# Cross-attention and feed-forward kernel: keys levelled over four quadrants by small loads, and another order of work in steps 0 and 1

**Profile.** One profiled execution on the slowest core, in us unless ns is written; L12 is line 12 of the kernel. 1 busy time (PEld: TensorE's weight loads), 2 busy tenths in 40 slices (PEclk: granted clock), 3 DMA queues, 4 the chain that ended last, 5 costly groups with the idle time before them and its releaser, 6 DMA issues.

```text
span 494.2 us, 13365 instructions
## 1 busy us (share of the span) xinstructions
PE 484.1 (98%) x5690; PEld 275.4 (56%) x5690; DVE 387.6 (78%) x624; ACT 303.4 (61%) x796; POOL 32.1 (7%) x92
## 2 busy tenths in 40 slices
PE   7999999999999999999999999999999999999997
PEld 4565464574736556473645647474655647364545
DVE  2798989879888969888896978888797777778623
ACT  3295668556684966667595766668486626456420
POOL 1100010101001010000101000000100000000000
PEclk9999999999999999999999999999999999999999
DMA  8996855918567391937649193855819284680000
GB/s 280 419 378 277 326 234 188 383 45 336 213 246 324 131 417 61 377 155 295 273 154 409 53 411 131 319 230 202 367 53 423 94 341 190 255 294 20 21 19 19
DMA packets 22336, 115.65 MB, mean 234 GB/s; under 512 B 3481, under 2 KB 3705, under 8 KB 9993
## 3 DMA queue, kind: packets, MB, share of 16 engines
q1 hardware_dynamic: 21776, 114.75, 59.8%
q10 hardware_dynamic: 502, 0.06, 0.1%
HBM read 111.13 MB, written 3.67 MB: 232 GB/s over the span
## 4 chain that ended last, share of the span: by engine, by line
PE 81%; DMA 8%; DVE 6%; ACT 2%; SPq 1%; issue 1%; DVEq 0%
PE attended L847 31%; PE scores L872 28%; PE bank_c L811 8%; DMA keys<-in_ctx 5%; DVE turned L505 3%; PE scores L832 2%; PE bank_a L882 2%; PE bank_a L881 2%; PE bank_a L885 2%; PE scores L902 2%; DMA x_norm<-in_x 2%; DMA keys<-in_L_xattn_Wq 2%; ACT probs L419 1%; DVE gmax L586 1%; PE bank_b L832 1%
## 5 line engine op out<-in xcount | busy, mean ns | idle before, releaser
L505 DVE STREAM_TRANSPOSE turned<-keys 128x768 f32<-128x768 f32 x244 | 219.4, 947 | 3.3 <-DMA keys<-in_ctx 2.3
L872 PE MATMUL scores<-turned,qT 32*56 32x384 f32 (+1 forms) x3072 | 171.0, 478 | 0.8 <-DVE turned L505 0.7
L847 PE MATMUL attended<-keys,probsT 125*56 125x512 f32 x768 | 168.2, 594 | 0.9 <-ACT probsT L378 0.9
L872 PE MATMUL scores<-turned,queries_of 32*56 32x384 f32 (+1 forms) x1024 | 162.2, 478 | 0.0
L378 ACT ACTIVATE probs<-probs 32x128 f32<-32x128 f32 (+1 forms) x240 | 72.1, 300 | 75.5 <-DVE probs L626 70.0
L872 PEld LDWEIGHTS scores<-turned,qT 32*56 32x56 f32 x3072 | 90.2, 124 | 50.3 <-issue 20.6
L847 PEld LDWEIGHTS attended<-keys,probsT 125*56 125x56 f32 x768 | 52.5, 130 | 104.4 <-issue 102.8
L378 ACT ACTIVATE qT<-queries_of 32x448 f32<-32x448 f32 (+2 forms) x182 | 95.6, 525 | 8.5 <-DVE queries_of L578 2.3
L872 PEld LDWEIGHTS scores<-turned,queries_of 32*56 32x56 f32 x1024 | 63.0, 124 | 26.3 <-issue 18.2
L419 ACT ACTIVATE probs<-scores,ebias 120x512 f32<-120x512 f32 x48 | 32.5, 685 | 52.1 <-DVE ebias L593 52.1
L378 ACT ACTIVATE xnT<-xn_turned 32x128 f32<-32x128 f32 (+1 forms) x192 | 56.4, 294 | 8.1 <-DVE xn_turned L548 3.6
(11 more groups left out here) (120 smaller groups left out, 339.7 us busy)
## 6 DMA issues: line engine op xcount, KB each, us to landing
keys<-in_ctx SPq DMA_DIRECT2D x95, 1024.0 KB, 8.6
x_norm<-in_x SPq DMA_DIRECT2D x32, 112.0 KB
x_res<-in_x SPq DMA_DIRECT2D x32, 112.0 KB
out<-x1n SPq DMA_DIRECT2D x30, 112.0 KB
keys<-in_ctx SPq DMA_DIRECT2D x1, 896.0 KB
keys<-in_L_xattn_Wk SPq DMA_DIRECT2D x1, 768.0 KB, 6.6
keys<-in_L_xattn_Wq SPq DMA_DIRECT2D x1, 768.0 KB, 8.5
probsT<-in_L_ffn_sign SPq DMA_DIRECT2D x2, 256.0 KB, 20.4
```

What stands on the lines that cost most here:

```text
L505: nc.vector.transpose(turned[:, j % SLOTS, :, :, :, :].rearrange("p g b k c -> p (g b k) c"), keys[par][:, :, :, :, QUAD * j:QUAD * (j + 1 ...
L847: mm = pe.matmul(attended[b * HALF:b * HALF + T, :], probsT[0:Q, k, b * HALF:b * HALF + T], keys[par][0:Q, g, b, k - KPG * g, :], start=(k ...
L872: mm = pe.matmul(columns[b * HALF:b * HALF + T, :, :, 0:n], q, turned[rows, j % SLOTS, :, b, :, 0:n], start=(j == 0), stop=(j == J - 1))
```

**Timings so far.**

- time, median of 3 runs: 496.21 us (495.55 to 497.02)
- the profiled execution: 495.8 us, span 494.2 us, granted clock 1.00
- TensorE matmuls busy: 484.1 us, 98%
- VectorE busy: 387.6 us, 78%
- ScalarE busy: 303.4 us, 61%
- chain that ended last: TensorE 81%, DMA 8%, VectorE 6%, ScalarE 2%
- of it attend / score matmuls: 31% / 28%
- DMA: 115.65 MB, 234 GB/s over the span

**Task.**

```python
def attend(text, features, Wq, bq, Wk, bk):
    Q = einsum('btx,dx->btd', text, Wq) + bq
    K = einsum('bpx,dx->bpd', features, Wk) + bk
    attn = softmax(einsum('btd,bpd->btp', Q, K) / sqrt(512), axis=-1)
    return einsum('btp,bpd->btd', attn, features)

def feed_forward(x, sign, scale):
    return einsum('bsi,io->bso', x, sign) * softplus(scale)

x = x + attend(layernorm(x), context, Wq, bq, Wk, bk)
out = x + feed_forward(layernorm(x), sign, scale)
```

**Modification.** From step 2 on each quadrant holds 375 keys. Nine keys of each batch and group that stood in quadrants 0 to 2 are loaded once more, after their large load has landed, into the three unused partitions of the fourth quadrant (six loads of 18 KB a step); the turns of a step wait for these. The score matmuls then have 375 columns in every quadrant, the unused score columns are filled with a very low number once, and transposes and attend take 128 rows in place of 125. In steps 0 and 1 the statistics and normalisation of x for steps 1 to 3 come at other places on VectorE, x for steps 1 and 2 is loaded from ScalarE's queue, and the first queries are spread in the order in which scores use them. The softmax bias takes one VectorE instruction in place of two.

```diff
+    COLS = GK // QUADS
+    assert Q * KT_N == S and KPG == C and GAPS == QUADS - 1 < KPG and COLS == KPG * QUAD - GAPS and T <= HALF and STEPS % 2 == 0 and 6 <= AHEAD <= SLOTS < J
...
+            def move_keys(p, g):
+                par = p % 2
+                sp.wait_ge(keys_loaded[par][g], (p // 2 + par) * 32 + (16 if is_last(p) and g == GROUPS - 1 else 0))
                 for b in range(2):
-                    sp.dma_start(dst[b * HALF:b * HALF + T, :], src[b]).then_inc(loaded, 16)
+                    at = p * (2 * S) + b * S + g * GK
+                    rows = ctx_rows[at:at + GK, :].rearrange("(q k) d -> q k d", k=KPG)[REST:REST + GAPS * QUAD, KPG - 1, :]
+                    sp.dma_start(keys[par][Q:128, g, b, 0:GAPS, :],
+                                 rows.rearrange("(i m) d -> i m d", m=QUAD)[:, 0:GAPS, :]).then_inc(keys_moved[par], 16)
...
-            sp.wait_ge(xn_ready, 1)
-            load_x(1, x_norm, x_norm_loaded)
...
             def step(p, par, half):
+                if not (is_first(p) or is_last(p, 0)) and p + 1 >= EVEN:
+                    move_keys(p + 1, 0)
                 if not is_first(p):
                     sp.wait_ge(x1_ready, p)
-                    load_x(p, x_res, x_res_loaded)
-                if p < 3:
+                    load_x(sp, p, x_res, x_res_loaded)
+                if p in (1, 2):
                     next_x(2 * p + 2)
+                if not (is_first(p) or is_last(p, 0)) and p + 1 >= EVEN:
+                    move_keys(p + 1, 1)
+                    move_keys(p + 1, 2)
...
+                for f in range(QUADS):
+                    for s in (1, 3):
+                        i = (f - s) % QUADS
...
-                copy(probsT[0:Q, KPG * g:KPG * (g + 1), :],
-                     bank[0:Q, 0:KPG * R].rearrange("q (k r) -> q k r", r=R)).then_inc(probsT_copied, 1)
+                copy(probsT[:, KPG * g:KPG * (g + 1), :],
+                     bank.rearrange("q (k r) -> q k r", k=KPG)[:, :, 0:R]).then_inc(probsT_copied, 1)
...
+            act.wait_ge(xn_ready, 1)
+            load_x(act, 1, x_norm, x_norm_loaded)
...
+                    act.wait_ge(xn_ready, 2)
+                    load_x(act, 2, x_norm, x_norm_loaded)
...
-                    dve.wait_ge(keys_loaded[par], half * 96 + par * 96 + (16 if is_last(p) else 0))
+                    if p >= EVEN:
+                        dve.wait_ge(keys_moved[par], (p - EVEN) // 2 * 96 + 96)
+                    else:
+                        for g in range(GROUPS):
+                            dve.wait_ge(keys_loaded[par][g], 32)
...
-                nc.vector.tensor_tensor(cmax[0:R, :], smax[0:R, :], crow[p % RING][0:R, :], ALU.add).then_inc(cmax_ready, 1)
-                dve.wait_ge(cmax_ready, p + 1)
-                nc.vector.tensor_tensor(ebias[0:R, :], crow[p % RING][0:R, :], cmax[0:R, :],
-                                        ALU.subtract).then_inc(ebias_ready, 1)
+                nc.vector.scalar_tensor_tensor(out=ebias[0:R, :], in0=smax[0:R, :], scalar=crow[p % RING][0:R, :],
+                                               in1=crow[p % RING][0:R, :], op0=ALU.add, op1=ALU.subtract,
+                                               reverse1=True).then_inc(ebias_ready, 1)
...
+            dve.wait_ge(first_loaded[1], 32)
+            for j in range(EARLY):
+                turn_thirds(1, 1, j, turned_parts)
...
-            dve.wait_ge(first_loaded[1], 32)
-            for j in range(EARLY):
-                turn_thirds(1, 1, j, turned_parts)
-                if j % 2 == 1:
-                    first_q_add(j // 2)
+            for yc in range(C - 1):
+                first_q_add(yc)
             dve.wait_ge(first_loaded[2], 32)
             for j in range(EARLY):
                 turn_thirds(2, 1, j, turned_ready)
                 if j == 1:
-                    for yc in range(EARLY // 2, C):
-                        first_q_add(yc)
+                    first_q_add(C - 1)
             for j in range(EARLY, SLOTS):
+                if j == EARLY + 1:
+                    x_stats(1)
+                    dve.wait_ge(xstat_ready, 2)
                 turn_thirds(1, 2, j, turned_ready)
-            x_stats(1)
-            dve.wait_ge(xstat_ready, 2)
-            turn(0, 0, 0, SLOTS)
-            x_aggregate(1)
-            for j in range(SLOTS + 1, J):
+                if j == EARLY + 1:
+                    x_aggregate(1)
+            for j in range(SLOTS, J):
...
-                    if ahead:
+                    if ahead and p > 1:
                         x_stats(ahead[0])
                         dve.wait_ge(xstat_ready, ahead[0] + 1)
                     turns(p, par, half, (J - 1,))
-                    if ahead:
+                    if ahead and p > 1:
                         x_aggregate(ahead[0])
...
+                if p == 1:
+                    x_stats(3)
+                    dve.wait_ge(xstat_ready, 4)
+                    x_aggregate(3)
...
+                    x_stats(2)
+                    dve.wait_ge(xstat_ready, 3)
+                    x_aggregate(2)
...
+                    if p == 1:
+                        x_normalise(3)
...
+                if p == EVEN - 1:
+                    dve.wait_ge(probsT_copied, (p + 1) * GROUPS)
+                    nc.vector.memset(
+                        scores[:, :, 0:KT_N * QUAD].rearrange("p i (g c) -> p i g c", g=GROUPS)[:, :, :, COLS:KPG * QUAD],
+                        LOW).then_inc(psum_set, 1)
                 if first:
-                    turns(*nxt, (0, 1, 2, 3))
-                elif not last:
+                    x_normalise(2)
+                    x_turn(2)
+                    c_column(2, p)
+                    turns(*nxt, (0, 1))
+                if not last:
                     turns(*nxt, (2, 3))
...
-                        mm = pe.transpose(bank[0:Q, k * R:(k + 1) * R], probs[0:R, KPG * g + k, 0:Q], ident[0:R, 0:R])
+                        mm = pe.transpose(bank[:, k * 128:k * 128 + R], probs[0:R, KPG * g + k, :], ident[0:R, 0:R])
...
-                            mm = pe.matmul(attended[b * HALF:b * HALF + T, :], probsT[0:Q, k, b * HALF:b * HALF + T],
-                                           keys[par][0:Q, g, b, k - KPG * g, :], start=(k == 0), stop=(k == KT_N - 1))
+                            mm = pe.matmul(attended[b * HALF:b * HALF + T, :], probsT[:, k, b * HALF:b * HALF + T],
+                                           keys[par][:, g, b, k - KPG * g, :], start=(k == 0), stop=(k == KT_N - 1))
...
+                    if is_first(p):
+                        pe.wait_ge(first_q_spread_act, 2 * j + 2)
                     if is_first(p) and j % QUADS == 0:
-                        pe.wait_ge(first_q_spread_act, 8 * (j // QUADS) + 8)
...
-                        n = REST if i == QUADS - 1 else QUAD
                         rows = slice(QUAD * i, QUAD * (i + 1))
-                        columns = scores[:, i, 0:KT_N * QUAD].rearrange("p (g k c) -> p g k c", g=GROUPS, c=QUAD)
                         for b in range(2):
                             if j % QUADS == i:
                                 q = queries_of[rows, place(p), j // QUADS, b, :]
                             else:
                                 q = qT[rows, (j - i) % QUADS - 1, j // QUADS, b, :]
-                            mm = pe.matmul(columns[b * HALF:b * HALF + T, :, :, 0:n], q,
-                                           turned[rows, j % SLOTS, :, b, :, 0:n], start=(j == 0), stop=(j == J - 1))
+                            columns = scores[b * HALF:b * HALF + T, i, 0:KT_N * QUAD]
+                            if p >= EVEN:
+                                columns = columns.rearrange("p (g c) -> p g c", g=GROUPS)[:, :, 0:COLS]
+                                k_rows = turned[rows, j % SLOTS, :, b, :, :].rearrange("p g k c -> p g (k c)")[:, :, 0:COLS]
+                            else:
+                                n = REST if i == QUADS - 1 else QUAD
+                                columns = columns.rearrange("p (g k c) -> p g k c", g=GROUPS, c=QUAD)[:, :, :, 0:n]
+                                k_rows = turned[rows, j % SLOTS, :, b, :, 0:n]
+                            mm = pe.matmul(columns, q, k_rows, start=(j == 0), stop=(j == J - 1))
```

More of the change, by code:

```diff
@@ L19 @@
 EARLY = 6
+EVEN = 2
 LOW = -1e30
@@ L38, in xattn_ffn_kernel @@
     GAPS = QUAD - REST
-    assert Q * KT_N == S and KPG == C and 96 < Q < 128 and T <= HALF and STEPS % 2 == 0 and 6 <= AHEAD <= SLOTS < J
+    COLS = GK // QUADS
+    assert Q * KT_N == S and KPG == C and GAPS == QUADS - 1 < KPG and COLS == KPG * QUAD - GAPS and T <= HALF and STEPS % 2 == 0 and 6 <= AHEAD <= SLOTS < J
     x_v = x.rearrange("(n b) t d -> n b t d", b=2)
@@ L100, in xattn_ffn_kernel @@
         smax = sb("smax", [128, 1])
-        cmax = sb("cmax", [128, 1])
         ebias = sb("ebias", [128, 1])
@@ L148, in xattn_ffn_kernel @@
         first_loaded = [sem(f"first_loaded{g}") for g in range(GROUPS)]
```

(80 more changed lines are left out.)

**Outcome.** Change in run time: +0.83%.

The changed kernel takes 500.31 us (median of 6 runs, 498.80 to 501.28) against 496.94 us before: ratio 1.0083, 95% interval 1.0066 to 1.0100, so it is slower. The profiled execution took 501.28 us with a span of 499.5 us; it is the slowest of the six, and about 1 us of its span lies behind the last VectorE instruction (at 495.59 us, before at 491.35 us), in the final store.

The account below looks back on a forecast made before the run. The prediction took TensorE to bound the kernel. Its gains, 3.4 us for columns, 0.6 us for the softmax bias and 2.5 us for the first three steps, summed to 6.5 us, giving 489.7 us, range 486.8 to 494.0 us.

Parts of the forecast that it names:

- the one on the small loads: Before a step's turns: small loads use up most of 3.6 us; up to 2.3 us more is absorbed by VectorE's idle time.
- The term for the columns: Score matmuls with 375 columns: 7.5 ns less a round, 0.24 us a step, 3.4 us over 14 steps from step 2.
- The term of 2.5 us for the order of steps 0 and 1: First three steps: moving x's statistics out from among the turns saves about 2.5 of 6.5 us of TensorE waits.
- The term of 0.6 us for the softmax bias: Last three steps, softmax on the chain: one instruction less with its gap saves 0.2 us each, 0.6 us in all.
- The way to the other side: Small loads 3 us late: 0.7 us lost a step over 13 steps, 9 us against 6.5 gained, about 499 us; slower 0.07.

**Why the prediction was wrong.**

It forecast 489.7 us and a faster kernel; the measured time is 500.31 us, slower by 0.83%.

The main cause: in steps 1 and 2 SyncE issues the small loads of two of the three key groups behind the load of x for a later step. That load waits until VectorE has normalised the x before it, which comes after the softmax bias of the step. It did so in the kernel before too (there this load went out at 72.53 us), but no keys stood behind it. In the changed kernel it went out at 76.25 us. SyncE issues in program order, so the small loads went out at 77.04 us although their large loads were down at about 71 us and the DMA engines idle, and the first turns of step 2 began at 81.49 us instead of 72.95 us. With the two entries swapped, and nothing else, the kernel takes 494.14 us: 6.2 us less, and less than before. Of the 8.5 us by which those turns were late, 5.3 us are VectorE waiting for the small loads, 2.1 us the later softmax of step 1, and the remaining 1.2 us the statistics of x that now stand between softmax and turns. With the swap and x of step 2 put back among the turns the kernel takes 493.15 us, still 3.5 us above the forecast; 2.5 us of that is what the forecast counted for the order of steps 0 and 1, which gained nothing (see below).

The step that failed is the one on the small loads. The forecast saw 3.6 us between the landing of the large loads and the first turns, expected the small loads to use up most of that, and let VectorE's idle time before the residual absorb up to 2.3 us more; so it put their cost at nothing. It was read from step 4 and taken for all steps. For the steady steps it held: the first turns wait 0.3 to 1.7 us from step 4 to step 12, and these steps are no longer than in the kernel without small loads (252.75 against 253.17 us from the softmax of step 3 to that of step 12). In step 4 the load of x stands behind the store, so it can't hold the small loads. In steps 1 and 2 it stands ahead of them, and the diff shows that; in steps 0 to 2 VectorE has no idle time before the residual to absorb anything (before, it waited there 2.3 us or more from step 3 on, and not at all in steps 0 to 2). The Trainium skill, "DMA: Bandwidth & Descriptors", in the section "Anatomy of one DMA", which describes loads issued by GpSimd, says that the DMA engines don't wait on semaphores: the wait is served on the issuing sequencer before dispatch. The traces agree for SyncE: a wait for x ahead of them kept four small loads unissued for about 6 us with the engines idle.

The term for the columns, 3.4 us, had the right pace: 0.84 ns a column and 0.24 us a step were forecast from attend and score, and score phases went from 10.49 to 10.26 us, or 3.2 us over 14 steps. In whole times it shows less sharply. With the order of steps 0 and 1 the same on both sides, the kernel with 375 columns and the small loads in time took 494.14 us (ratio to before 0.9949) and the one with 384 and 348 columns 496.01 us (1.0011), by these ratios 0.6% or 3.1 us; for the kernel with 375 columns and no small loads (495.11 us, 0.9980) against the same one it is 0.3% or 1.5 us. Each of these differences is uncertain by about 1.2 us. The forecast left out that the transposes came out shorter with the change, 1.23 us a step for 1.30 us; whether by the 128 rows or by their new places in the bank was not tested.

The term of 2.5 us for the order of steps 0 and 1 was wrong; it is nothing or a small loss. That order without the levelling (but with the shorter softmax bias and the 128-row transposes) takes 496.01 us against 495.66 us, and in its trace the softmax of step 4 starts 0.9 us later than before; the shorter steps behind make that up. The forecast counted TensorE's waits for turns (5.4 us) and took part of them as a gain. They did go, to 0.5 us, but the softmax of step 1 did not start sooner: VectorE is what sets the pace there, from the landing of the keys of step 1 at 47.3 us on, and moving its work about does not shorten it. Worse, x of step 2 now goes ahead of the turns and lands after 47 us; putting it back alone took the changed kernel from 500.31 to 499.13 us, with intervals that overlap.

The term of 0.6 us for the softmax bias was 0.2 us too large. It counted the instruction taken out with its gap, 0.2 us in each of the last three steps; but the one that stays is longer (0.22 us for 0.16 us), and from the start of the softmax (the reduction of the scores on VectorE) to the end of the bias it was 2.21 us in place of 2.34 us, 0.13 us a step or 0.4 us in all. Between the starts of the softmax of step 13 and of step 15 it is part of a gain: 54.84 us with the order alone, 55.18 us before. The changed kernel took 55.36 us there. The last group of large loads comes down late in step 14, the small loads come behind it, and VectorE waits 4.39 us, 1.8 us of it for the large loads. The small loads account for at most 0.3 us of the loss, since the kernel without them took 55.06 us; why that is more than 54.84 us is open.

The way to the other side that was named, small loads landing 3 us too late, 499 us, had the right wait; that its time is nearly right is luck. It was placed in 13 steps with 0.7 us each and set against a full gain of 6.5 us; it happened in two steps, with 5.3 and 2.2 us of waiting, by the order of the queue, and the gain was not there in full.

Still open: why the kernel without any small loads (495.11 us) is not faster than the one that issues them first (494.14 us); the spans of their profiles agree within 0.1 us.

**What to carry to other kernels.**

When a load is added to a queue, read the whole program order of that queue in every step it is added to, the first steps too: an entry behind a wait is as late as that wait, however idle the DMA engines are. Where the pace is set by one engine, the other engines' waits for it are no measure of what reordering its work can gain; only less work, or an earlier input, is. The row-tiled matmuls of this kernel went at the pace of their longest quadrant (384, 384, 384 and 348 columns took 10.49 us, the same 1500 as four times 375 took 10.26 us), so evening them out paid by the columns taken off the longest; it pays only if it adds nothing ahead of the turns.

**What the runs showed of the hardware that was not expected.**

In the changed kernel the wait in step 2 reached TensorE's clock. In windows of 2 us (PE busy first after the length, then PEld, VectorE, ScalarE and GpSimd; the granted clock is the third figure from the end):

```profile
96.00:98.00 2.00, 0.56 (x19) 0.22 (x16) 1.91 (x4) 0.32 (x2) 0.13 (x1) 1.00 1.08 324
98.00:100.00 2.00, 0.67 (x16) 0.01 (x1) 1.97 (x4) 0.83 (x3) 0.86 (x3) 0.95 0.99 397
100.00:102.00 2.00, 2.00 (x32) 0.86 (x40) 2.00 (x3) 1.85 (x7) 0.00 (x0) 0.50 1.01 414
102.00:104.00 2.00, 2.00 (x48) 0.77 (x32) 1.28 (x3) 1.84 (x7) 0.53 (x2) 0.70 0.76 235
```

TensorE was busy 1.2 of 4 us, and the granted clock was 0.50 after that, the lower of its two levels (1.2 GHz). It cost nothing visible: the softmax of step 2 began right behind VectorE's own work, with no wait for the scores. Nor does it go with the loss: of the six runs of the changed kernel two had a mean granted clock of 1.000 and took 498.95 and 500.22 us.
